# Graph layers on eight cores: layer 1 logits as one product over a block-diagonal copy, new planned orders

### Which function is being tuned?

```python
def _L1_gnn_ref(x, G, proj_kernel, proj_bias, attn_fst, attn_snd):
    h = (x @ proj_kernel + proj_bias).reshape(b, n, H, C_HEAD)
    lf = jnp.einsum('bnhc,hc->bnh', h, attn_fst)
    ls = jnp.einsum('bnhc,hc->bnh', h, attn_snd)
    logit = lf[:, :, None, :] + ls[:, None, :, :]
    logit = jax.nn.leaky_relu(logit, negative_slope=ALPHA)
    logit = jnp.where(G[..., None] == 1, logit, NEG_INF)
    attn = jax.nn.softmax(logit, axis=2)
    out = jnp.einsum('bijh,bjhc->bihc', attn, h)
...
x = _layernorm(x + _L0_gnn_ref(...))   # three GRU steps
x = _layernorm(x + _L1_gnn_ref(...))   # eight heads
x = _layernorm(x + _L2_gnn_ref(...))   # one head, softmax over axis 1, elu
x = _layernorm(x + _L3_gnn_ref(...))   # one head
```

### What does the change do?

The row terms and the column terms, each in three BF16 parts, are laid out from partition 0 and from partition 32, and the tile of transposed terms is preset with ones. VectorE builds `by_head` for each graph: a constant part that picks each head's row terms, and a block-diagonal copy of the column terms (rows 64 to 87). One product of `rows` and `by_head` over 512 columns then gives both terms of four heads. In the norm, 1/std is released by itself ahead of the shift. In the GRU, the two tanh of gates r and z are issued once these two gates are filled, the third gate's copy follows, and `pre`, `nn`, `dd` share buffers with `hn` and `tr`. The planner gets longer durations (x1.1 on three engines), a lag of 270 in place of 190, and other weights of urgency.

```diff
-LAT = 190
+MARGIN = 1.1
+LAT = 270
+CONSTS = 7000
+SPREAD = 1250
-LEAN = [[1849060, -783638, -6515738], ...
+LEAN = [[828265, 1522393, 3835937], ...
...
-        T[engine, part] = (spent, [...])
+        T[engine, part] = (spent * (1 if engine in ("pe", "sp") else MARGIN), [...])
...
+                if layer == 1:
+                    deps += [of("dve", "spread", q, u // 2)]
...
-"X": 690 if layer == 1 else cost(20, 168)
+"X": 450 if layer == 1 else cost(20, 168)
...
-        tr, tz, hn, pre, nn, dd = ([sb(f"{n}_{c}", [P, TOK]) for c in range(KC)]
-                                   for n in ("tr", "tz", "hn", "pre", "nn", "dd"))
+        tr, tz, hn = ([sb(f"{n}_{c}", [P, TOK]) for c in range(KC)] for n in ("tr", "tz", "hn"))
+        pre, nn, dd = hn, tr, hn
+        by_head = per_stream("by_head", lambda n: [P, H, P], BF16)
...
+                settle(pool.memset(rows[s][:], 1.0))
...
-                pool.tensor_scalar(minus_mean[s][w][:, 0:n], mv[s][w][:, 0:n, 0], -1.0, 0.0, ALU.mult, ALU.add)
                 settle(pool.tensor_scalar(veps[s][w][:, 0:n], mv[s][w][:, 0:n, 1], 1.0, EPS, ALU.mult, ALU.add))
-                settle(pool.tensor_tensor(rstd..., veps..., minus_half[:, 0:n], ALU.pow))
+                pool.tensor_tensor(rstd..., veps..., minus_half[:, 0:n], ALU.pow).then_inc(shift_ready[s][w], 1)
+                settle(pool.tensor_scalar(minus_mean[s][w][:, 0:n], mv[s][w][:, 0:n, 0], -1.0, 0.0, ALU.mult, ALU.add))
+                pool.wait_ge(shift_ready[s][w], 2 * count - 1)
                 pool.tensor_tensor(shift..., minus_mean..., rstd..., ALU.mult).then_inc(shift_ready[s][w], 1)
...
+                    pe.wait_ge(spread[s], nth(q, k, graphs=1))
                     row = rows[s][:, k, :]
                     pe.matmul(bank[:], ident_b[:], neg1[p][:, g0 + k, :]..., start=True, stop=False)
-                    pe.matmul(bank[:], row, sel16[:, HU * half:HU * (half + 1), :]..., start=False, stop=False)
-                    for h in range(HU):
-                        last = pe.matmul(bank[:, h * P:(h + 1) * P], sel16[:, H + HU * half + h, :], row,
-                                         start=False, stop=(h == HU - 1), skip_group_check=True)
-                    return last
+                    return pe.matmul(bank[:], row, by_head[s][:, HU * half:HU * (half + 1), :]..., start=False, stop=True)
...
-                if gate == GATES - 1:
+                if gate:
                     last.then_inc(gates_filled[c], 1)
...
+                act.wait_ge(gates_filled[c], 2 * g + 1)
+                if g:
+                    act.wait_ge(h_ready[c], g)
                 act.activation(tr[c][:], bank3(gates_rz[c], 2)[:, 0, :], ACT.Tanh, ...)
+                act.activation(tz[c][:], bank3(gates_rz[c], 2)[:, 1, :], ACT.Tanh, ...).then_inc(z_ready[c], 1)
+
+            def gate_hn(g, c):
+                act.wait_ge(gates_filled[c], 2 * (g + 1))
                 act.activation(hn[c][:], bank3(gates_ih[c], 2)[:, 1, :], ACT.Identity, ...).then_inc(r_hn_ready[c], 1)
-                if g:
-                    act.wait_ge(e_ready[c], g)
-                act.activation(tz...)
...
+            def spread_heads(q, k):
+                s = STREAM[q]
+                if k:
+                    dve.wait_ge(att_filled[s], filled(q, at(q, 1, "X", 2 * k - 1)))
+                else:
+                    dve.wait_ge(*drained(q, at(q, 1, "R")))
+                side = slice(SIDE, SIDE + 3 * H)
+                dve.tensor_tensor(by_head[s][2 * SIDE:2 * SIDE + 3 * H], rows[s][side, k, :].unsqueeze(1).to_broadcast([3 * H, H, P]),
+                                  pick[side, :].unsqueeze(2).to_broadcast([3 * H, H, P]), ALU.mult).then_inc(spread[s], 1)
...
-                    dve.wait_ge(shift_ready[s][w], count)
+                    dve.wait_ge(shift_ready[s][w], 2 * count - 1)
```

More of the change, by code:

```diff
@@ L36 @@
 SLOPE = 0.2
+SIDE = 32
 EPS = 1e-5
@@ L110 @@
 IDENT_READY = 1600
-LEAN = [[1849060, -783638, -6515738], [2535094, -2783905, -5768258], [-313736, 67244, -2168820], [-7035160, -520822, 2302105], [3816452, -6511932, -2603951], [-5834053, 2796377, -2453728], [1243313, 702122, 2404943], [-2659354, 1428812, 2228406], [-427301, -4355595, -3233944]]
-PAIR_LEAN = [-20024, 596435, -2109744, -2212246, -7189736, 2699971, -47706, -6363526]
+LEAN = [[828265, 1522393, 3835937], [208795, -987220, 1996748], [413192, 844872, -2819819], [810138, -492345, -374424], [-1065283, 1391911, 936224], [-315440, -994813, 1131181], [-986090, -2341687, -2580326], [3271899, 158843, -216432], [-982004, 835658, 493889]]
+PAIR_LEAN = [-22680, -279075, -590904, -2466091, -3101659, -967744, -787115, -1067713]
 LOADS = (["wT_0", "wih_0", "wih_1", "wih_2", "xT_0", "vectors", "whh_0", "whh_1", "whh_2", "x_0", "adj_0", "xT_1", "x_1", "adj_1", "wT_1", "wT_2", "bias1"]
@@ L139, in task @@
     def task(engine, part, spent, *after):
-        T[engine, part] = (spent, [(b, lag + WAKE.get((b[0], engine), 0) if lag else lag) for b, lag in after if b])
+        T[engine, part] = (spent * (1 if engine in ("pe", "sp") else MARGIN), [(b, lag + WAKE.get((b[0], engine), 0) if lag else lag) for b, lag in after if b])
     def of(engine, *part, lag=LAT):
@@ L156, in loaded @@
         return of("sp", "load", name, lag=2000)
-    task("dve", ("consts",), 4300)
+    task("dve", ("consts",), CONSTS)
     task("dve", ("biases",), 400, loaded("vectors"), of("dve", "consts", lag=0))
-    task("dve", ("heads",), 1200, loaded("bias1"), of("dve", "biases", lag=0))
+    task("dve", ("heads",), 2700, loaded("bias1"), of("dve", "biases", lag=0))
     for gate in range(GATES):
@@ L175, in tasks @@
             task("pe", ("panel", q), 860, *deps, *([of("dve", "centre", int(m[1]))] if m != "bias" else []), of("dve", "heads"))
-            task("dve", ("panel", q), 700, of("pe", "panel", q), of("dve", "panel", q - 1, lag=0))
+            task("dve", ("panel", q), 1000, of("pe", "panel", q), of("dve", "panel", q - 1, lag=0))
         if what != "terms":
@@ L222, in tasks @@
                     if g:
-                        deps += [of("dve", "gates_u", g - 1, c), of("act", "gates_u", g - 1, c)]
+                        deps += [of("dve", "gates_u", g - 1, c), of("act", "gates_rz", g - 1, c)]
                         deps += [of("pe", "gates_h", g - 1, KC - 1, GATES - 1, lag=0)]
@@ L235, in tasks @@
             last = [of("dve", "gru", g - 1, c), of("act", "gru", g - 1, c, lag=0)] if g else []
-            task("act", ("gates_u", g, c), 1074, of("pe", "gates_u", g, c, GATES - 1), of("dve", "biases"), *last)
-            task("dve", ("gates_u", g, c), 800, of("act", "gates_u", g, c, lag=LAT - 358), *last[:1])
+            task("act", ("gates_rz", g, c), 720, of("pe", "gates_u", g, c, 1), of("dve", "biases"), *last)
+            task("act", ("gates_hn", g, c), 360, of("pe", "gates_u", g, c, GATES - 1), of("act", "gates_rz", g, c, lag=0))
+            task("dve", ("gates_u", g, c), 800, of("act", "gates_hn", g, c), *last[:1])
             task("act", ("gru", g, c), 400, of("dve", "gates_u", g, c))
@@ L255, in tasks @@
         more = POOL_APPLY * (n - 1)
-        task("pool", ("norm0", q), 1350, of("dve", "norm0", q))
+        task("pool", ("norm0", q), 1600, of("dve", "norm0", q))
         if n > 1:
@@ L303, in tasks @@
                 deps += [att("dve", (2, "X", 0), 2)]
-            spent = {"T": cost(0, 218), "P": 748 if layer == 1 else 718, "R": cost(20, 56), "X": 690 if layer == 1 else cost(20, 168),
-                     "Y": 436 if layer == 1 else cost(0, 109), "O": 660, "A": 218 if layer == 1 else cost(0, 432)}[kind]
+            spent = {"T": cost(0, 218), "P": 748 if layer == 1 else 718, "R": cost(20, 56), "X": 450 if layer == 1 else cost(20, 168),
+                     "Y": 436 if layer == 1 else cost(0, 109), "O": 750, "A": 218 if layer == 1 else cost(0, 432)}[kind]
             task("pe", part, spent, *deps)
@@ L311, in tasks @@
             elif kind == "P":
-                scaled = of("pool", "norm0", q) if layer == 1 else att("pool", A1, lag=LAT - more) if layer == 2 else att("pool", (2, "A", 0), 2, lag=LAT - more)
+                scaled = of("pool", "norm0", q, lag=LAT - 560) if layer == 1 else att("pool", A1, lag=LAT - 560 - more) if layer == 2 else att("pool", (2, "A", 0), 2, lag=LAT - 560 - more)
                 if layer == 1:
-                    task("dve", part, 450, me("pe"), scaled)
+                    task("dve", part, 540, me("pe"), scaled)
                 else:
@@ L318, in tasks @@
                 if u == n - 1:
-                    task("pool", part, cost(844, 168) if layer == 1 else cost(848, 20), drain[b])
+                    task("pool", part, cost(950, 120) if layer == 1 else cost(950, 40), drain[b])
             elif kind == "R":
@@ L322, in tasks @@
                 drain[b] = me("act")
+                if layer == 1:
+                    for k in range(n):
```

(83 more changed lines are left out.)

3 lines of the change are left out of this document (2 added, 1 removed).

### What does the profiler show before the change?

The page is one execution under the profiler, slowest core; times in us unless marked ns, Lnnn a source line. Parts: engine busy times, 40 slices in busy tenths (PEclk is TensorE's granted clock), DMA queues, the critical chain, the costliest instruction groups (busy, mean ns, idle before and its releaser), DMA issues.

```text
span 421.8 us, 9836 instructions; the slowest of 8 cores (419.2 to 421.8 us)
## 1 busy us (share of the span) xinstructions
PE 404.5 (96%) x3619; PEld 378.2 (90%) x3637; DVE 263.8 (63%) x676; ACT 272.4 (65%) x792; POOL 179.6 (43%) x425
## 2 busy tenths in 40 slices
PE   7999999999999999999999999999999999999993
PEld 6889999998889999999999899899999997888882
DVE  4676554458457565675655483948556576678864
ACT  2433544346896653664599765557687589998793
POOL 1022324345305753555544152474734333238575
PEclk9999999999999999999999999999999999999997
DMA  7840000022000000220000000000000000000002
GB/s 196 235 132 2 2 1 2 2 62 64 2 2 2 0 2 7 57 64 2 26 27 2 2 2 2 2 2 2 25 27 3 2 0 2 2 2 2 2 2 101
DMA packets 6815, 11.26 MB, mean 27 GB/s; under 512 B 880, under 2 KB 2288, under 8 KB 6768
## 3 DMA queue, kind: packets, MB, share of 16 engines
q1 hardware_dynamic: 6768, 10.63, 8.6%
HBM read 8.53 MB, written 2.10 MB: 25 GB/s over the span
## 4 chain that ended last, share of the span: by engine, by line
PE 69%; POOL 7%; DVE 7%; ACT 6%; DMA 5%; issue 3%; SPq 2%; POOLq 0%; DVEq 0%
PE gates_rz L785 9%; PE gates_rz L786 8%; PE gates_rz L787 8%; PE gates_ih L785 5%; PE gates_ih L787 4%; PE gates_ih L786 4%; PE node_bank L861 3%; PE att_bank L998 3%; DMA bias<-in_proj_b 3%; PE att_bank L1023 2%; PE node_bank L913 2%; PE att_bank L785 2%; PE att_bank L803 2%; PE att_bank L1006 2%; PE att_bank L975 2%
## 5 line engine op out<-in xcount | busy, mean ns | idle before, releaser
L706 POOL TENSOR_TENSOR dd<-h_feat,nn 128x256 f32<-128x256 f32 x48 | 35.9, 754 | 92.0 <-ACT nn L1071 91.9
L785 PE MATMUL gates_rz<-h_hi,whh_hi 128*128 128x256 f32 x192 | 57.9, 302 | 0.8 <-issue 0.8
L785 PE MATMUL gates_rz<-u_hi,wc_hi 128*128 128x256 f32 x192 | 57.0, 297 | 0.1
L1060 ACT ACTIVATE tr<-gates_rz,half_b 128x256 f32<-128x256 f32 x48 | 22.6, 470 | 49.6 <-PE gates_ih L787 49.2
L786 PE MATMUL gates_rz<-h_lo,whh_hi 128*128 128x256 f32 x192 | 53.7, 280 | 0.0
L787 PE MATMUL gates_rz<-h_hi,whh_lo 128*128 128x256 f32 x192 | 53.7, 280 | 0.0
L786 PE MATMUL gates_rz<-u_lo,wc_hi 128*128 128x256 f32 x192 | 53.6, 279 | 0.0
L787 PE MATMUL gates_rz<-u_hi,wc_lo 128*128 128x256 f32 x192 | 53.6, 279 | 0.0
L1100 ACT ACTIVATE prob<-prob,mtop 128x128 f32<-128x128 f32 x128 | 49.8, 399 | 2.0 <-DVE mtop L1309 1.6
L1309 DVE TENSOR_REDUCE mtop<-prob 128x4 f32<-128x512 f32 (+2 forms) x50 | 28.4, 571 | 27.4 <-ACT prob L1095 27.1
L1243 DVE SCALAR_TENSOR_TENSOR pre<-tr,hn 128x256 f32<-128x256 f32 x48 | 21.4, 446 | 37.9 <-ACT hn L1061 37.9
(11 more groups left out here) (243 smaller groups left out, 1305.8 us busy)
## 6 DMA issues: line engine op xcount, KB each, us to landing
h_feat<-in_xT SPq DMA_DIRECT2D x8, 256.0 KB, 6.0
x_in<-in_x SPq DMA_DIRECT2D x8, 256.0 KB, 6.8
out<-result SPq DMA_DIRECT2D x7, 256.0 KB, 2.0
adj_in<-in_adj SPq DMA_DIRECT2D x8, 128.0 KB, 6.6
y<-in_wT SPq DMA_DIRECT2D x2, 256.0 KB, 5.7
xn<-in_wih SPq DMA_DIRECT2D x2, 256.0 KB, 6.2
y<-in_whh SPq DMA_DIRECT2D x2, 256.0 KB, 7.2
below<-in_wih SPq DMA_DIRECT2D x1, 256.0 KB, 3.5
```

The costliest lines, as they stand in the source:

```text
L706: pool.tensor_tensor(dd[c][:], h_feat[r][:, c, :], nn[c][:], ALU.subtract).then_inc(d_ready[c], 1)
L785: pe.matmul(o, w_hi, x_hi, start=start, stop=False, skip_group_check=True)
L1060: act.activation(tr[c][:], bank3(gates_rz[c], 2)[:, 0, :], ACT.Tanh, bias=half_b[:, c:c + 1], scale=0.5)
```

### How fast was the old version?

| what | value |
|---|---|
| time, median of 3 runs | 423.04 us (422.77 to 473.92) |
| the profiled execution: its own time | 423.63 us |
| its span, slowest core (all: 419.2 to 421.8) | 421.8 us |
| PE busy | 404.5 us, 96%, 3619 instructions |
| DVE busy | 263.8 us, 63%, 676 |
| ACT busy | 272.4 us, 65%, 792 |
| POOL busy | 179.6 us, 43%, 425 |
| chain that ended last | PE 69%, POOL 7%, DVE 7%, ACT 6%, DMA 5% |
| granted TensorE clock, mean of each core | 0.995 to 0.998 |

### Did it help?

Run time went up by 0.78%.

The changed kernel takes 426.45 us (median of 4 runs, 425.66 to 427.16) where the kernel before takes 422.98 us: ratio 1.0078, 95% interval 1.0066 to 1.0091. It is slower by 3.5 us. Measured once more on another chip the ratio was 1.0054 (1.0036 to 1.0073).

What follows compares the result with a forecast made beforehand. TensorE was taken to bound the kernel up to about 340 us, then ScalarE and chains across engines. Sum: 423.0 - 5.0 + 1.5 + 0.5 - 1 - 0.5 - 2 = 416.5 us, range 410.5 to 422.

Steps and rivals of the forecast that it cites:

- 1/std first and the split gates: Norm and GRU: 1/std released before the shift, -1 us; tanh no longer waiting for the third gate, -0.5 us in the sum.
- The one product, its VectorE copies and the new orders: Layer 1 logits and plan: shorter product -5.0 us, copies +1.5 us, larger VectorE constants at the start +0.5 us, orders -2 us.
- The gain of 5.0 us by the shorter product: Layer 1 logits before 340 us: 22 groups each lose four narrow products, 0.23 us of TensorE per group.
- The copies on VectorE: Between transposed terms and logits: 16 copies of 1.2 to 1.4 us, 20 us in all; chains at the end pay +1.5 us.
- the least certain term: Tail: new orders planned with longer waits leave more slack for late arrivals, -2 us.
- The -1 us for 1/std: Last chain: 1/std released before the shift, about 0.4 us earlier at each of some three norms.
- +0.5 us was forecast: Start of the kernel: the larger constants on VectorE may cost 0.5 us.
- The forecast's strongest way to a slower kernel: Tail: longer planned durations push attention work there, copies on every last chain; 8 to 10 us longer, about 427 us.
- The chance given to "within 2%": Whole kernel: time within 2% of the kernel before, chance 0.63; faster by over 2% 0.32, slower by over 2% 0.05.

### Why was the prediction wrong?

**The main cause.** The new orders took back what the one product gave, and 1/std first with the split gates cost 2.0 us on top. 1/std first and the split gates had been forecast to gain 1.5 us; alone, in the old orders and with the old product, they took the kernel to ratio 1.0047. The one product, its VectorE copies and the new orders, forecast to gain 5.0 us together, gained nothing: with them added the ratio is 1.0054 to 1.0078, 0.3 to 1.3 us more. With the new orders and the old product the ratio was 1.0200. From 1.0047 that is 6.5 us for the orders, or 4 us if all of a lower granted clock at that run's start (0.87 between 15 and 30 us) is taken off; the product with its copies then gave back 4 to 6 us. The orders' cost lies mostly in the tail, behind the last gate product: with the old product it was 73.8 us on core 1 in the old orders and 78.1 us in the new. These prices hold for this sequence of steps. In the other sequence they turn round: product and copies in the old orders cost 3.8% (1.0047 to 1.0424), and the new orders then gain 3.3 to 3.5%.

**The gain of 5.0 us by the shorter product: right in size.** The forecast was four narrow products of 57 ns less, in 22 groups that stand where TensorE is the limit. Putting the narrow products back and leaving the copies out, with all orders kept, cost 4 to 6 us. That is the product net of its copies, and about 1.5 us of it is in the tail, where the forecast gave a shorter product no worth.

**The copies on VectorE, forecast at 1.2 to 1.4 us each and +1.5 us at the end: the size of one right, the cost to the kernel dependent on the order.** They took 1.31 us each. Put into the old orders, copies and product together took the kernel from ratio 1.0047 to 1.0424, with 11.2 us of waits of TensorE for them. With the new orders no such wait is listed. So the new orders were needed for the copies; they were not a separate term with a gain of its own. What the copies cost by themselves in the new orders was not measured.

**"The new orders ... leave more slack for late arrivals ... so the gain is in the tail, where fillers stand: -2 us": this is the step that failed.** It was called the least certain term and still had the wrong sign. The tail of core 1 went from 73.8 to 76.6 us. What I left out is that the new plan has more planned idle time for TensorE in the tail and puts fillers into it: 493 in place of 275. They stand in TensorE's fixed order and hold up the real products behind them. With 231 of them the changed kernel was 0.4% faster on the same chip, 1.7 us, and its tail 74.9 us in place of 76.8 us; in the kernel before, 225 more cost 2.0%. Without any, the clock was granted at 0.84 between 360 and 380 us and the tail was 78.6 us. So fillers explain some 1.7 us, more than half of the 2.8 us by which the tail grew, and less than half of what the orders cost with the old product. The larger factor and lag are not what added the fillers: with factor 1.0 and lag 190 and the new weights there were 512, and the ratio was 1.0353. Which part of the rest is due to the weights, to the single durations that were raised or to the shorter planned product stays open.

**1/std first, and the gate split, forecast at -1.5 us together: wrong sign.** Alone, they cost 2.0 us (ratio 1.0047). The -1 us for 1/std was to come from the last chain; the tail kept its 73.8 us. The gate products, which none of the forecast's terms touched, follow each other more slowly: 213.5 us in all on core 1 became 215.9 us with these parts alone, and 213.6 became 216.1 us on core 6. In the changed kernel, by the same intervals between starts, the gate products together with the term products of the layer 1 logits (all but the mask) took 218.9 + 2.1 = 221.0 us where they took 213.5 + 9.8 = 223.3 us, 2.3 us less, though 23 groups at 0.22 us should give 5.1. The 2.4 us of slower gate products are most of the 2.8 us missing. The gate products also start later, 14.35 against 13.57 us on core 1 (the medians of the eight cores are 13.9 and 12.4 us), behind fillers and constants of the start, for which +0.5 us was forecast. Together this is most of the 4.0 us by which the last gate product fell short of a gain of 5.0 us.

Why the gate products became slower was not tested. The tiles that they stream (`h_hi`, `u_hi` and their low parts) lie 4,128 bytes lower, an odd multiple of 32, since the smaller selection tiles stand ahead of them; the projections stream tiles that did not move, and kept their 283 ns. Against it stands that the aggregation products, whose two tiles (`edges`, `h_node`) moved as far, kept their 276 ns; they have 128 columns in place of 256. The gate split and the norm are in the same kernels, so no run separates these. The Trainium skill, in "SBUF — State Buffer", section "Operand start alignment", says that any multiple of the element size is a legal start. Both placements here are legal by that, and no run here shows what either costs.

**The other side.** The forecast's strongest way to a slower kernel was a tail 8 to 10 us longer, by work pushed into it and the copies on every last chain, at 427 us. The time was close to that, 426.45 us, by another sum: a tail 2.8 us longer and a main part that gained a fifth of what was expected (1.0 of 5 us). The chance given to "within 2%" held; the range, 410.5 to 422, did not.

### What carries over to other kernels?

Where an optimizing planner fixes the orders, a change of code and a change of plan are two changes: run the old code in the new orders and the new code in the old ones before giving either a price, and expect each price to depend on the other. Count what the plan inserts: filler products placed by planned idle time are work in a fixed order, and where the real idle time is shorter than the planned one they take real time on the engine that they were to keep warm. And take the time of an engine-bound stretch from starts of successive instructions, for the instructions that the change does not touch as well.

### What did the runs show of the hardware?

- A TensorE that is 97% busy (409.3 us) stood in a slower kernel than one at 96%. The Trainium skill, in "Trainium Kernel Development and Optimization", section "Performance Expectations", calls the matmul busy time "a bad metric" for how close a kernel is to its limit, because matmuls are pipelined. The trace agrees that it misleads, for one more reason: 36.0 us of it were fillers.
- Fillers cost: 225 more, 57 ns apart (12.8 us), made the tail of the kernel before 7.7 us longer. With none in the tail the granted clock was 0.84 to 0.94 in the stretches from 340 to 400 us, between 375 and 381 us at 0.50, the lower of its two levels (1.2 GHz), and the tail was 78.6 us where it was 74.9 us with 231. The Trainium skill, in "TensorE: Matmul & The Clock Gate", section "HAM oscillation — how this bites in real kernels", tells the same of kernels that wait between their products.
- The same gate product took 279 ns in the kernel before and 280 to 282 ns in every kernel with the new code, on all chips used, while projections kept 283 ns. Over the 1728 gate products of a core it came to 2.4 us, from start to start, in the kernel that had only 1/std first and the gate split (213.5 and 215.9 us, core 1). Its cause was not isolated.
